# First attention of a gated two-layer network: order of the context's load, the last key copy and the context's turn

## The diff under test

SyncE loads the context of batch b + 1 ahead of the first query moves of batch b, where it was loaded after them. TensorE turns the next context right after the last `contexts`, ahead of the batch's product; only the first is turned ahead of the loop. ScalarE copies the last keys ahead of the next batch's heads, and squares the second half of the output after the copy of the sums.

```diff
@@ -292,8 +292,9 @@
             sp.dma_start(env["bs_row"][:], env["L1_xattn_bs_"].unsqueeze(0).broadcast_to([P, P])).then_inc(done, 16)
             for b in range(NB):
                 if b:
-                    load_ctx(b)
                     move_queries(b - 1, 1)
+                if b + 1 < NB:
+                    load_ctx(b + 1)
                 move_queries(b, 0)
 
             sp.wait_ge(S["ctx_turned"], NB)
@@ -407,10 +408,14 @@
 
             out_tiles = ((0, 1, 2), (3, 4, 5), (6,), (7,))
 
-            for b in range(NB):
+            def turn_ctx(b):
+
                 wait(pe, S["kt_copied"], 4 * b)
                 pe.wait_ge(S["ctx_loaded"], 16 * b + 16)
                 turn(straight, lambda i: cx[:, i * P:(i + 1) * P]).then_inc(S["ctx_turned"], 1)
+
+            turn_ctx(0)
+            for b in range(NB):
                 for i in range(4):
                     if i == 0:
                         pe.wait_ge(S["x_tail"], b + 1)
@@ -445,6 +450,8 @@
                 turn_keys(b, 3)
                 contexts(b, 2)
                 contexts(b, 3)
+                if b + 1 < NB:
+                    turn_ctx(b + 1)
                 pe.wait_ge(S["g_copied"], b + 1)
                 pe.wait_ge(S["k_exp"], 4 * b + 4)
                 for j in range(HT):
@@ -551,14 +558,13 @@
                         norm_x(act, b + 1)
                     if i == 3 and b >= 1:
                         copy_out(b - 1, 1)
+                copy_keys(b, 3)
                 if b + 1 < NB:
                     heads(b + 1)
-                copy_keys(b, 3)
-                if b >= 1:
-                    square_out(b - 1, 1)
                 act.wait_ge(S["g_mm"], b + 1)
                 act.activation(gt[:], acc_ps[:, 0], ACT.Copy).then_inc(S["g_copied"], 1)
                 if b >= 1:
+                    square_out(b - 1, 1)
                     root(b - 1)
                 if b + 2 < NB:
                     row_root(act, b + 2)
```

## The program it belongs to

```python
qh = einsum('bcn,oc->bon', layernorm(x), Wq)   # 8 heads of 64, n = 1024
kh = einsum('bcn,oc->bon', ctx, Wk)
vh = einsum('bcn,oc->bon', ctx, Wv)
qh = softmax(qh, axis=-2) * SCALE              # over the 64 rows of a head
kh = softmax(kh, axis=-1)                      # over n
context = einsum('bhdn,bhen->bhde', kh, vh)
out = einsum('bhde,bhdn->bhen', context, qh)
out = einsum('bcn,oc->bon', out, Wo) + bo
out = out / max(norm(out, axis=1), 1e-12) * g * sqrt(128)
x = x + tanh(g_xattn[0]) * out
```

## The kernel as it stood

| what | value |
|---|---|
| time, median of 3 runs | 1761.83 us (1757.44 to 1774.91) |
| profiled execution: time, span | 1769.51 us, 1767.6 us |
| mean granted TensorE clock | 0.966 of full |
| PE / DVE / ACT / POOL busy | 92% / 72% / 58% / 45% |
| PE waits 100 to 640 us: for the copy of the keys (ACT L499) | 33.9 us, 13 times, longest 4.0 |
| PE waits 100 to 640 us: for the copy of the sums (ACT L560) | 9.6 us, 14 times, longest 0.7 |
| clock in 362.7 to 371 us, and in 372.2 to 375 us | 0.50, 1.00 |

### One profiled run, no edit

The page is one execution under the profiler, slowest core; times in us unless marked ns, Lnnn a source line. Parts: engine busy times, 40 slices in busy tenths (PEclk is TensorE's granted clock), DMA queues, the critical chain, the costliest instruction groups (busy, mean ns, idle before and its releaser), DMA issues. The chain is left out here.

```text
span 1767.6 us, 26835 instructions
## 1 busy us (share of the span) xinstructions
PE 1629.4 (92%) x10027; PEld 1451.1 (82%) x10027; DVE 1268.2 (72%) x1657; ACT 1025.3 (58%) x1620; POOL 791.7 (45%) x413
## 2 busy tenths in 40 slices
PE   5988999999899979999889999999999999789999
PEld 4877888888788867788779999989998999677887
DVE  3876788777788755777676888787887787566553
ACT  5666667666766642433377777777777777441000
POOL 2343334333443330000067888888787777710000
PEclk9998999988999989999999999999999999889999
DMA  7322222222222240433156676667666666803332
GB/s 281 89 74 74 64 60 60 64 77 76 74 71 60 62 142 28 139 95 95 48 116 134 138 161 136 148 140 134 149 148 133 134 135 147 224 27 95 95 95 72
DMA packets 146789, 189.71 MB, mean 107 GB/s; under 512 B 23408, under 2 KB 114672, under 8 KB 146672
## 3 DMA queue, kind: packets, MB, share of 16 engines
q1 hardware_dynamic: 146672, 188.17, 42.7%
HBM read 64.31 MB, written 8.45 MB: 41 GB/s over the span
## 5 line engine op out<-in xcount | busy, mean ns | idle before, releaser
L1299 POOL TENSOR_TENSOR x_pt_l<-x_pt_land,x_pt_h 128x1024 fp32r<-128x1024 f32 x128 | 305.0, 2404 | 124.9 <-ACT x_pt_h L1479 124.9
L1363 PE MATMUL acc<-x_pt_h,x_v_l 128*128 128x256 f32 x1024 | 292.3, 285 | 0.0
L1363 PE MATMUL acc<-x_pt_h,x_v_h 128*128 128x256 f32 x1024 | 291.8, 285 | 0.3 <-POOL x_pt_l L1299 0.3
L1363 PE MATMUL acc<-x_pt_l,x_v_h 128*128 128x256 f32 x1024 | 291.4, 285 | 0.0
L320 POOL TENSOR_TENSOR a_qs<-a_qs,a_qrec 128x1024 f32<-128x1024 f32 x64 | 121.8, 1902 | 294.2 <-DVE a_qrec L601 294.2
L1363 PEld LDWEIGHTS acc<-x_pt_h,x_v_h 128*128 128x128 f32 x1024 | 194.8, 190 | 3.2 <-POOL x_pt_l L1299 0.5
L1363 PEld LDWEIGHTS acc<-x_pt_l,x_v_h 128*128 128x128 f32 x1024 | 194.4, 190 | 2.6
L1363 PEld LDWEIGHTS acc<-x_pt_h,x_v_l 128*128 128x128 f32 x1024 | 194.8, 190 | 0.0
L1479 ACT ACTIVATE x_pt_h<-x_pt_land 128x1024 fp32r<-128x1024 f32 x128 | 128.3, 1050 | 84.3 <-PE acc L1363 62.1
L403 PE MATMUL acc<-a_kt,a_ct 128*128 128x128 f32 x1024 | 139.9, 295 | 39.4 <-ACT a_kt L499 39.4
L403 PEld LDWEIGHTS acc<-a_kt,a_ct 128*128 128x128 f32 x1024 | 132.1, 209 | 42.2 <-ACT a_kt L499 42.2
(11 more groups left out here) (273 smaller groups left out, 4282.8 us busy)
## 6 DMA issues: line engine op xcount, KB each, us to landing
x_pt_land<-x_p SPq DMA_DIRECT2D x256, 256.0 KB, 4.9
a_qt<-a_qb SPq DMA_DIRECT2D x256, 128.0 KB, 2.7
f_lands<-f_blocks SPq DMA_DIRECT2D x112, 128.0 KB, 2.7
stage<-in_ctx SPq DMA_DIRECT2D x17, 512.0 KB, 3.8
X<-in_x SPq DMA_DIRECT2D x16, 512.0 KB, 11.2
w_rows<-in_L_ffn_W SPq DMA_DIRECT2D x16, 512.0 KB, 7.4
x_kn_f<-in_ctx SPq DMA_DIRECT2D x16, 512.0 KB, 6.2
x_rcp_all<-sums SPq DMA_DIRECT2D x64, 128.0 KB, 4.0
```

Source lines behind the costliest of these rows:

```text
L1299: pool.tensor_tensor(pt_l[h % 3][:, t], pt_land[h % 3][:, t], f32(pt_h[h % 2][:, t]), ALU.subtract).then_inc(S["pt_tail"], 1)
L1363: mm = pe.matmul(out, w[:, k, e, :], moving(x, k), start=k == 0 and e == 0 and n == 0, stop=k == NT - 1 and e == 1 and n == 2)
```

## Timing with the edit

The edit saved 4.3% of the run time.

The changed kernel takes 1690.3 us in the median (1687.5 to 1691.49, 4 runs), the kernel before, run beside it, 1766.49 us. The ratio is 0.9567, with a 95% interval of 0.9512 to 0.9622: 76.2 us, or 4.3%, less. The profiled execution took 1689.45 us, with a span of 1687.6 us and a mean clock of 0.988.

What follows compares the result with a forecast made beforehand. TensorE was taken to bound the first attention: about 33.4 us a batch, 15 times 501, is 68 us less, the first wait gives 2 more, some 4 us are kept back; forecast 1696 us, range 1682 to 1718.

Steps and rivals of the forecast that it cites:

- one step, on which waits bring half clock: End of a batch on TensorE: after a 3.23 us wait 16 instructions take 3.78 us, against 2.05 after 2.15 us.
- its base: First attention: one batch with TensorE never at half clock, 35.8 us, less 2.15 and about 0.7, is 33.0 us.
- the load as what held the head back: End of a batch, ScalarE: the context head waits 2.01 us for its load, queued behind the query moves.
- The turn over the copy of the sums: End of a batch, TensorE: the context's turn fills the wait for the 0.60 us copy, about 0.7 us a batch.
- the wait left over: End of a batch: GpSimd's tails and VectorE's scaling end about when the next keys are due, leaving an estimated 0.4 us.
- The 4 us held back for early batches and small waits: First attention: some 4 us of gain kept back for early batches, whose loads share the queues, and small mid-batch waits.
- What lies ahead of the first copy: Ahead of the stretch of batches: the first wait gives 2 us more gain.
- The way to a slower end: Tail waits, late root and scaling hold TensorE at half clock some 10 us a batch: 38.4 us, 1768 us; no own chance.

## Afterwards

### Why the prediction was right, and where its sizes were off

**What was forecast, and what came.** 1696 us was forecast, with a range of 1682 to 1718; 1690.3 us was measured, against 1766.49 us before. The gain was put at 66 us and came out at 76.2. The mechanism held; two terms were too careful, and one step, on which waits bring half clock, was too simple.

**The cause of the gain: the last key copy stood behind the next batch's heads.** TensorE could not sum the last keys until ScalarE had copied them, and ScalarE first formed two heads (the fp32r parts of x and context), the second of which waited for its load. TensorE waited 39.4 us for that copy in 15 batches. With ScalarE's order changed alone (copy first, squaring of the output later) the kernel took 1698.6 us, against 1769.7 us of the kernel before beside it: nearly all of the gain.

**The wait cost more than its length.** The forecast took a batch at full clock, not an average one, as its base. Between the first and the last copy of the sums TensorE's idle time fell by 43.9 us, and its busy time by 31.3 us for the same 3,472 instructions, as the granted clock went from 0.94 to 1.00. With the wait put back into the changed kernel, 2.49 us in 15 batches (37.4 us), it took 1748.5 us, 58.2 us more; 22.6 us of it were busy time at a clock of 0.96. About 2 us of these are not the clock's: with only the load moved ahead, the wait still split the last sums in two, the clock was 1.00, and TensorE was busy 2.0 us longer than after the whole change. The other 20 us are, and it was the gaps put back that brought them. The Trainium skill, TensorE: Matmul & The Clock Gate, Part 1 (The HAM clock gate), says that the gate knows two levels and goes by how busy the engine has been. This case agrees: stretches of the kernel before show 0.50 and 1.00, and without the gaps the clock is 1.00 from the first copy of the sums to the last.

**Long waits and half clock.** The forecast took it from two batches that the long gaps bring half clock and the short ones do not. In the kernel before, a wait of 1.96 us was followed by it and one of 2.86 us was not, and equal waits of 2.49 us were followed by it in 12 of 15 batches. The forecast was not hurt by this, as the change took the waits away altogether.

**The load was no cause beside the copy, but a good part of the remedy by itself.** The forecast named the load as what held the head back, which is so; the gains do not add. With only the load moved ahead, the kernel took 1717.7 us: the wait for the keys fell from 39.4 to 16.3 us, at most 1.1 us each, and the clock was 1.00. With the load put back late in the changed kernel it took 1694.1 us, 3.8 us more. The early load acts through the head ahead of the copy; once the copy goes first, a late load keeps TensorE waiting in three of the batches, by 0.7 us at most.

**The turn over the copy of the sums.** The forecast had it hide the 0.7 us wait, and the wait did fall from 11.0 us to 0.7 us. The kernel with both ScalarE's order and the early turn took 1694.1 us, the one with ScalarE's order alone 1698.6 us, so the turn is worth about 4.5 us, though single runs of the two overlap (1692.6 to 1696.5 and 1695.3 to 1705.2 us). In their traces the first and the last copy of the sums are 495.6 and 500.6 us apart. The early turn takes part of its gain back: it no longer stands between the batch's product and the next keys, where it covered VectorE's scaling of the product, and that brings the 0.15 us wait into view.

**The term that was mis-sized: the wait left over.** A batch was put at 33.4 us, 33.0 of undisturbed work and 0.4 of wait for GpSimd's tails and VectorE's scaling. It took 32.95 us. The wait was 0.15 us. The rest of the batch was 32.8 us, some 0.2 less than reckoned; the two blocks that the wait had split, 1.95 and 2.05 us, run as one in 3.74 us. Over 15 batches that is 15 x 0.45 = 7 us. The 4 us held back for early batches and small waits were not needed either: after the second copy of the sums nothing but that 0.15 us stands in the changed kernel's list up to the last. What lies ahead of the first copy gained 2.6 us, where 2 were forecast.

**The way to a slower end did not open.** The forecast's rival was that the tails, root and row scaling now hold TensorE at half clock. In the batch around 352 us GpSimd's two tails end at 356.39 us and VectorE's scaling of the product at 356.35, and TensorE wants the next keys at 356.3: on time to within 0.15 us. The profile puts this wait down to the tails, but the scaling sets it as well: with the key copy delayed, the tails ended 2.2 us ahead of the keys, and the 0.15 us stayed. Faster tails alone would gain nothing here. The root and row scaling end before the output's turn, which shows no wait. The margin is gone: in the one batch in which the tails came later, the wait was 0.34 us.

### What to carry to other kernels

At the end of a batch, list what each engine has in its own order behind an operand that arrives late. Here a copy that TensorE needed at once stood behind two copies that were needed only later. The Trainium skill, Trainium Architecture — The Big Picture, Inside one NeuronCore, says that each engine has its own instruction stream and meets the others only through semaphores. The traces fit this: TensorE got its keys only when ScalarE had come to them in its own order. The cure can then be an order on the engine that delivers. To price a wait on TensorE, compare batches with and without it at full clock, and count the slower instructions behind it: here 37.4 us of waits cost 58 us. When two parts of a change end the same wait, undo each by itself, since their single gains (52 us for the load, 71 us for the copy) add to more than the whole.

### What the runs showed of the hardware

- Equal waits of 2.49 us before equal work led to half clock in 12 of 15 batches and not in 3. In the kernel before, one of 1.96 us was followed by 3.39 us for the 16 instructions (2.05 us at full clock), while one of 2.86 us was followed by 2.05. The length of a wait by itself did not decide it. The two rows of the kernel before:

```profile
212.59 2.05 PE L403 MATMUL acc<-a_kt,a_ct 128*128 128x128 f32 x16 [2.86 <-ACT a_kt L499]
...
552.43 3.39 PE L403 MATMUL acc<-a_kt,a_ct 128*128 128x128 f32 x16 [1.96 <-ACT a_kt L499]
```

- With equal waits the outcome was not scattered. The 16 instructions took 3.38, 3.14, 2.89 and 2.65 us in four batches in a row, then 2.05, and later 3.64 twice, 3.42, 3.17, 2.94, 2.69 and 2.46, then 2.05 again. The slow batches were all equally long, 37.3 us against 35.7: what moved from batch to batch was where the half clock began. What sets that stays open.
- With the load alone moved, waits of 1.1 and 0.7 us a batch, a few us apart, left the clock at 1.00 in every batch from 54 to 550 us. In some batches of the kernel before, the half clock lasts until some 9 us after the wait (362.71 to 372 us); in the run with the repeated copy it costs only 1.6 us a batch. Why stays open.
